# conv3 and y1 on 32-wide quarters of the TensorE array, in a four-layer convolution kernel

## The diff under test

conv3: each matmul now takes 32 rows of weights and of c2 instead of 64, the quarter that holds the two groups of its output channels (the other 32 rows of the weights were zero for them), and the loops are turned: both channel halves of one pixel quarter, then those of the other. y1: each column half is replaced by two 32-wide quarters, one for each channel half k; they are no longer summed in PSUM but lie in separate partitions, and the later product with `ews` sums them. So `y1s` holds the high part in one half of the partitions and the low part in the other, `wsum` (the bias) is non-zero in one of the two quarters only, and y1s is not cleared any more. ScalarE scales `wd` instead of VectorE. VectorE makes the low part of z's piece 2 ahead of the wait for the averages, forms `wsum * mean` while GpSimd computes the power, and multiplies by the power's result in one step behind it.

```diff
-        N_CONST = 5 + ORDER + 1
+        N_CONST = 4 + ORDER + 1
@@ gpsimd
-            nc.gpsimd.memset(as32(y1s[:, :, :]), 0.0).then_inc(const_ready, 1)
@@ scalar
             nc.scalar.copy(w3_h[:, :, :], w3t_sb[:, :, :]).then_inc(w3h_ready, 1)
+            act.wait_ge(pb_in, 16)
+            nc.scalar.mul(ew[:, GAIN_COLS], wd, L1_GAIN).then_inc(wdg_ready, 1)
...
-            act.wait_ge(y1_done, 2)
+            act.wait_ge(y1_done, 2 * KT)
@@ vector
             nc.vector.memset(zeros, 0.0).then_inc(zeros_ready, 1)
+            nc.vector.memset(wsum[:, :], 0.0).then_inc(wsum_ready, 1)
...
-            nc.vector.reduce_sum(wsum[:, :], wd, axis=AX.X).then_inc(wsum_ready, 1)
-            nc.vector.tensor_scalar(ew[:, GAIN_COLS], wd, L1_GAIN, None, ALU.mult).then_inc(wdg_ready, 1)
+            dve.wait_ge(wsum_ready, 1)
+            for h in range(2):
+                q = quad(2 * h)
+                nc.vector.reduce_sum(wsum[q, :], wd[q, :], axis=AX.X).then_inc(wsum_ready, 1)
...
             nc.vector.bn_aggr(z_mv[:, 0:2], z_st[:, :, :].rearrange("p i s -> p (i s)")).then_inc(zmv_done, 1)
+            z_low(2)
             dve.wait_ge(zavg_done, 1)
...
+            dve.wait_ge(wsum_ready, 3)
+            nc.vector.tensor_scalar(z_nm[:, :], wsum[:, :], z_gl[:, 0:1], -1.0, ALU.mult, ALU.mult).then_inc(znm_done, 1)
             dve.wait_ge(zrs_done, 1)
-            nc.vector.tensor_scalar(z_nm[:, :], z_gl[:, 0:1], z_rs[:, 0:1], -1.0, ALU.mult, ALU.mult).then_inc(znm_done, 1)
             dve.wait_ge(znm_done, 1)
-            dve.wait_ge(wsum_ready, 1)
-            nc.vector.tensor_scalar(y1_b[:, :], wsum[:, :], z_nm[:, 0:1], None, ALU.mult).then_inc(y1b_done, 1)
-            z_low(2)
+            nc.vector.tensor_scalar(y1_b[:, :], z_nm[:, :], z_rs[:, 0:1], None, ALU.mult).then_inc(y1b_done, 1)
             z_low(3)
...
-                q = quad(2 * h + 1)
-                low(y1s[q, h, :], y1[q, :], y1s[q, h, :]).then_inc(y1s_ready, 1)
+                low(y1s[rows(1 - h), h, :], y1[rows(h), :], y1s[rows(h), h, :]).then_inc(y1s_ready, 1)
@@ tensor
-            for m in range(KT):
-                for c in range(2):
-                    pe.wait_ge(c2_done, c + 1)
+            for c in range(2):
+                pe.wait_ge(c2_done, c + 1)
+                for m in range(KT):
                     for h in range(2):
-                        i = mm(ps[:, CONV3 + h * KT + m, qs(c)], w3bd[rows(h), ms(m)], c2[rows(h), qs(c)],
-                               start=(c == 0 and (m, h) != (0, 0)), stop=True, skip_group_check=True)
+                        q = quad(2 * h + m)
+                        i = mm(ps[:, CONV3 + h * KT + m, qs(c)], w3bd[q, ms(m)], c2[q, qs(c)],
+                               start=(c == 0 and (m, h) != (0, 0)), stop=True, tile_position=(q.start, 0), skip_group_check=True)
                         if c == 1:
                             i.then_inc(conv3_done, 1)
...
-            for k in range(KT):
-                for h in range(2):
-                    i = mm(ps[rows(h), Y1_BANK, :], wdt4[:, k, 0:MID], z[:, k, hs(h)], start=(k == 0), stop=(k == KT - 1))
-                    if k == KT - 1:
-                        i.then_inc(y1_done, 1)
+            for h in range(2):
+                for k in range(KT):
+                    q = quad(2 * h + k)
+                    mm(ps[q, Y1_BANK, :], wdt4[:, k, 0:QUAD], z[:, k, hs(h)], start=True, stop=True,
+                       tile_position=(0, q.start)).then_inc(y1_done, 1)
```

## The program it belongs to

```python
# layer 0, G = 4 groups, 64 middle channels, w3: (256, 16, 1, 1)
out = relu(gconv(x * m1, w1, 0)) * m2
out = relu(gconv(out, w2, 1)) * m2
z = relu(gconv(out, w3, 0) + x)
# layer 1, W_down: (8, 256)
mu, var = mean(z), var(z)                    # over all channels and pixels
xn = (z - mu) * rsqrt(var + 1e-6)
y = einsum('bchw,mc->bmhw', xn, W_down)
x = z + 0.3 * einsum('bmhw,mc->bchw', y, W_down)
# layer 2: t, p, g = projections of x; softmax(t'p) g; Wz; batch norm; + x
# layer 3: projections, Taylor sums, Wz, group norm, + x
```

## Where the time went without the edit

| what | value |
|---|---|
| time, median of 3 (lowest to highest) | 90.78 us (90.71 to 90.98) |
| profiled execution: time, span | 90.49 us, 88.7 us |
| busy: PE / DVE / ACT / POOL | 93% / 74% / 56% / 39% |
| chain that ended last: PE / DVE / DMA / ACT / issue | 78% / 7% / 5% / 4% / 2% |
| of the chain: L983 (conv3) / L1041 (y1) | 2% / 2% |
| granted TensorE clock | 9 in each of the 40 slices (full) |

### One profiled run, no edit

How to read it: one execution, slowest core, us unless ns; L and a number is a source line. 1 busy time by engine, 2 the same in 40 slices (tenths; PEclk the granted TensorE clock), 3 DMA queues, 4 the chain that set the end, 5 groups by cost and what they waited for, 6 DMA issues and landing times.

```text
span 88.7 us, 1355 instructions
## 1 busy us (share of the span) xinstructions
PE 82.8 (93%) x454; PEld 63.0 (71%) x454; DVE 65.6 (74%) x152; ACT 49.4 (56%) x95; POOL 34.6 (39%) x51
## 2 busy tenths in 40 slices
PE   6989999999999999999999999999998999998920
PEld 2322857687487788889898999998965978565710
DVE  5977993894695974999386758886599997687730
ACT  4253250895266399996894949810026554571850
POOL 6902346598207005902969542900032015020400
PEclk9999999999999999999999999999999999999999
DMA  2899000000000000000000000000000000000075
GB/s 51 304 398 381 18 0 0 0 0 0 0 4 7 0 0 0 0 0 0 7 4 0 0 0 0 0 0 7 0 0 0 0 0 0 0 4 0 0 257 216
DMA packets 2278, 3.68 MB, mean 41 GB/s; under 512 B 224, under 2 KB 1632, under 8 KB 2272
## 3 DMA queue, kind: packets, MB, share of 16 engines
q1 hardware_dynamic: 1984, 3.18, 9.8%
q10 hardware_dynamic: 288, 0.42, 1.5%
HBM read 2.55 MB, written 1.05 MB: 41 GB/s over the span
## 4 chain that ended last, share of the span: by engine, by line
PE 78%; DVE 7%; DMA 5%; ACT 4%; issue 2%; DVEq 0%; ACTq 0%
PE ps L1125 13%; PE ps L1206 10%; PE ps L1092 9%; PE ps L1107 8%; PE ps L950 6%; DMA pa<-in_pack_a 5%; PE ps L1084 4%; PE ps L993 3%; PE ps L994 3%; PE ps L999 3%; PE ps L983 2%; PE ps L939 2%; PE ps L1041 2%; DVE bn_st L809 2%; PE ps L972 2%
## 5 line engine op out<-in xcount | busy, mean ns | idle before, releaser
L760 DVE TENSOR_REDUCE nmx<-ps 128x1 f32<-128x1024 f32 x8 | 9.8, 1222 | 5.3 <-PE ps L1092 5.2
L543 ACT CAST et_h<-ps 128x512 fp32r<-128x512 f32 x16 | 8.6, 589 | 3.5 <-PE ps L1107 2.9
L644 DVE TENSOR_TENSOR et_l<-ps,et_h 128x512 fp32r<-128x512 f32 x16 | 10.2, 681 | 0.4 <-ACT et_h L543 0.4
L537 ACT ACTIVATE ex<-ps,nmx 128x1024 f32<-128x1024 f32 x8 | 9.1, 1132 | 0.0
L1107 PE MATMUL ps<-ident,ex 128*128 128x128 f32 x64 | 8.4, 274 | 0.0
L931 PE MATMUL ps<-const-bfloat16-1.0 128*128 128x512 bf16 x22 | 7.4, 479 | 0.8 <-PEq L1315 0.8
L1107 PEld LDWEIGHTS ps<-ident,ex 128*128 128x128 f32 x64 | 7.3, 140 | 1.0 <-issue 0.2
L428 POOL TENSOR_TENSOR v<-x_sb,z 128x512 f32<-128x512 f32 x4 | 5.2, 1302 | 5.1 <-ACT x_sb L549 5.0
L1084 PE MATMUL ps<-p_h,t_h 128*128 128x512 f32 x16 | 6.6, 414 | 0.0
L1092 PE MATMUL ps<-p_h,t_l 128*128 128x512 f32 x16 | 6.4, 400 | 0.0
L1092 PE MATMUL ps<-p_l,t_h 128*128 128x512 f32 x16 | 6.3, 395 | 0.0
(11 more groups left out here) (216 smaller groups left out, 203.2 us busy)
## 6 DMA issues: line engine op xcount, KB each, us to landing
x_sb<-in_x SPq DMA_DIRECT2D x2, 512.0 KB, 4.5
out<-z SPq DMA_DIRECT2D x4, 128.0 KB, 2.0
w2t_sb<-in_w2t SPq DMA_DIRECT2D x1, 384.0 KB, 5.5
w3t_sb<-in_w3t SPq DMA_DIRECT2D x1, 384.0 KB, 5.8
wz_in_sb<-in_wz3t SPq DMA_DIRECT2D x1, 256.0 KB, 6.0
out<-z SPq DMA_DIRECT2D x1, 256.0 KB, 2.6
out<-z ACTq DMA_DIRECT2D x1, 256.0 KB, 2.8
pb<-in_pack_b SPq DMA_DIRECT2D x1, 164.0 KB, 4.9
```

The costliest lines, as they stand in the source:

```text
L537: nc.scalar.activation(ex[:, i % 2, :], pair(SCORE[i]), ACT.Exp, bias=nmx[:, i:i + 1], accum_out=rsum[:, i:i + 1]).then_inc(ex_done, 1)
L543: nc.scalar.copy(et_h[:, b * HT:(b + 1) * HT, ms(i)], bank(TRANS + b).rearrange("p (j n) -> p j n", j=HT)).then_inc(eth_ready, 1)
L644: return nc.vector.tensor_tensor(dst, src, as32(high), ALU.subtract)
L760: nc.vector.tensor_reduce(nmx[:, i:i + 1], pair(SCORE[i]), axis=AX.X, op=ALU.max, negate=True).then_inc(mx_done, 1)
```

## A guess before measuring

TensorE was taken to bound the kernel from conv3 to the first gain product; 0.45 us for the averages and 0.9 for y1 make 1.35, less 0.05 for small waits, giving 89.5 us, range 89.1 to 90.2.

## Timing with the edit

The edit saved 0.97% of the run time.

| what | value |
|---|---|
| time after, median (lowest to highest) | 89.84 us (89.72 to 90.12) |
| time before, on the same chip | 90.76 us (90.71 to 90.98) |
| ratio after / before | 0.9903, 95% interval 0.9879 to 0.9927 |
| profiled execution: time, span | 89.76 us, 87.8 us |

The account below looks back on a forecast made before the run.

Parts of the forecast that it names:

- y1's matmuls in four 32-wide column quarters: Before the first gain product: y1 falls from 1.87 to 0.95 us, 0.9 us less, all of it on the path.
- The rival mechanism: In y1: four column tiles run one after another, 3.5 us, 1.6 more than now; kernel 91.9 us; slower given 0.05.
- conv3 in quarters: In conv3's matmuls: 1.96 us falls to 1.0 to 1.4 us, 0.6 to 0.95 less, not all of which counts.
- That the statistics could not start sooner: Ahead of the averages: conv3's first channel half, no earlier than now, starts VectorE's statistics, which ScalarE's square follows.
- y1s in time: Before the first gain product: y1s come about 1.1 us sooner, in time or nearly for TensorE at 25.75.
- its three terms: Ahead of y1s: averages 0.45 us sooner; a bias step of 0.21 us and a low part of z, about 0.7, leave.
- The scaling of wd: On ScalarE: it falls where ScalarE has time, and nothing hangs on it.
- the averages' term: Behind conv3: TensorE reaches the averages at 21.48, their input is ready at 20.96, so they move up only about 0.45 us.

## Review

### Why the prediction was right in direction and range, and too large in size

The forecast was 1.3 us less, 89.5 us; measured were 0.92 us less, 89.84 us against 90.76.

**The main cause: y1's matmuls in four 32-wide column quarters.** y1 fell from 1.87 to 0.99 us, on the path, directly in front of the last projections. With y1 alone put back to halves the kernel took 90.87 us, ratio to the kernel before 1.0003 (0.9979 to 1.0026); the stretch from conv3 to the first scores product grew by 0.85 us, of the 0.99 us that the whole change had taken from it. The prediction had 0.9 us, from 234 ns for a piece with two side by side and half of that with four. That step held. The rival mechanism, by which the four column tiles run one after another (3.5 us), did not occur. The Trainium skill, "TensorE: Matmul & The Clock Gate", Part 3, "Measured speedup vs the span model", reports a measured speedup of 2.38 times for three column tiles of 32, with 512 columns streamed. This trace agrees with the direction and shows four tiles at 1.89 times the speed of two (1.87 / 0.99).

**conv3: the duration was right, the worth was wrong.** The prediction put conv3 in quarters at 1.0 to 1.4 us; it took 1.16. It then said that the averages would move up by 0.45 us, from 21.48 to just behind the square's end at 20.96. They moved up by 0.09 us, from an end at 21.82 to one at 21.73. This is the term that was sized wrong, and the largest part of it is a reading: 21.48 is where the chain of waits books the first averages product, and the chain gives time to an instruction only from the end of its predecessor. The timeline has the real start:

```profile
20.76 0.20 ACT L514 ACTIVATE z_mv<-z_mv 128x1 f32<-128x1 f32 x1 [0.51 <-DVE z_mv L725]
...
21.08 0.42 PEld L1034 LDWEIGHTS ps<-z_mv,mean_w 128*128 128x128 f32 x2
21.31 0.28 PE L1034 MATMUL ps<-z_mv,mean_w 128*128 128x2 f32 x2
```

Before the change the weights were loaded from 21.08 on, beneath the last projection, and the product started at 21.31. The square had ended at 20.96. The changed kernel's product started at 21.15, 0.14 us behind its square's end at 21.01. So only 0.16 us were to be had at the start and not 0.45, and 0.07 us of them went again, as the first pair then took 0.35 us instead of 0.28; its weights were no longer loaded beneath a projection (the pair took 0.28 us in the three kernels in which they were, and 0.35 us in the four in which they were not). Of the 0.36 us between forecast and outcome, 0.17 are the reading (21.48 against 21.31), 0.14 the step from the square's end to the product, 0.05 a square that ended later, as conv3 itself started 0.05 us later, and 0.07 the longer pair, less the 0.07 by which the forecast 0.45 lay under 21.48 - 20.96. With conv3 alone put back to halves the stretch grew by 0.16 us (the kernel took 90.00 us against 89.84) for 0.80 us more in its matmuls. The rest is lost in the wait for the statistics: with one of the four pieces left out of them the stretch became 0.31 us shorter, and conv3 in quarters was then worth 0.47 us instead of 0.16; with conv3 in halves, leaving that piece out changed nothing (13.56 us both times).

**That the statistics could not start sooner was right.** The first add behind conv3 starts 1.14 us after conv3's start, before (15.70 - 14.56) and after (15.75 - 14.61), and 1.15 us with conv3 alone put back to halves. In the turned loops the last matmuls of the first channel half come behind those of both halves' first pixel quarter; whether 32-row matmuls in the old loop order would let the add start sooner was not tried.

**y1s in time: right, with a lead that was sized too large.** The prediction had y1s 1.1 us sooner, though its three terms, 0.45 us for the averages, 0.21 for a bias step and 0.7 for a low part of z, add up to 1.36. They came 0.8 us sooner (the second half at 26.24 against 27.03). The averages ended 0.09 us sooner, and with the two moved steps VectorE's `ews`, the last operation ahead of y1s, started 0.94 us sooner (23.78 against 24.72); then VectorE waited 0.17 us for ScalarE's split of y1, which before the change it did not. It still was enough: the first gain product started at 25.99 with the first half ready at 25.53. But only 0.32 us of these 0.46 were slack, as 0.14 us pass between y1s and the product even where TensorE waits for it. VectorE's order (a low part of z moved into the wait for the averages, and one bias step less behind the power) was needed for it. With the order alone put back, y1s came 0.70 us later, TensorE stood idle for 0.25 us in front of that product, the stretch grew by 0.45 us and the kernel took 90.14 us. The prediction counted the order as what brings y1s in time, and not as a gain of its own, and that held.

**The sum.** 0.85 us for y1, with VectorE's order in place, and 0.16 us for conv3 make 1.01 us, against 0.99 us measured in the stretch. Each stretch is from one profiled execution; by the medians y1 cost 1.03 us (90.87 against 89.84) and conv3 0.16, which is less than the intervals resolve. The scaling of wd on ScalarE is at 13.37 to 13.78, where ScalarE then sits idle until 15.75, and shows in no wait; it was not tried alone. Of the forecast's 1.3 us, 0.3 to 0.4 us were too much in the averages' term, which is nearly all of the miss.

### What to carry to other kernels

Before a saving is booked as far as the next input's readiness, read the consumer's own start in the timeline: the chain's time for it begins where its predecessor ends, which here was 0.17 us later than the real start (21.48 against 21.31). Then add the step from the last producer's end to the consumer's start, 0.14 us here. The same holds for the slack of an input: 0.6 us by the chain's start were 0.32 us once the real start and the step were taken. A saving ahead of a wait is worth only the distance to the chain that feeds the wait (0.16 of 0.80 us), one behind it, on a dense engine, is worth its full size (0.85 of 0.88 us), as long as the producers that had slack are moved up with it (0.45 us were lost where they were not).

### What the hardware showed beyond the expected

VectorE's low part of piece 2, moved in front of the averages, runs from 20.69 while GpSimd subtracts two tensors as well. GpSimd's pair of subtractions takes 3.01 us then (1.31 and 1.76 one by one), against 2.53 us (1.29 and 1.31) in the kernel with VectorE's old order:

```profile
19.44 3.01 POOL L401 TENSOR_TENSOR z_l<-z,z_h 128x512 fp32r<-128x512 f32 x2
...
20.69 0.63 DVE L645 TENSOR_TENSOR z_l<-z,z_h 128x512 fp32r<-128x512 f32 x1
...
22.45 0.57 POOL L404 TENSOR_TENSOR z_rs<-z_ve,mhalf 128x1 f32<-128x1 f32 x1
```

The Trainium skill, "SBUF — State Buffer", section "SBUF: two separate sides", says that a GpSimd operation that reads SBUF and a VectorE operation with two SBUF inputs take a shared pair of ports as an exclusive lock, so that the one that starts first blocks the other. The traces agree in both directions. Here GpSimd's second subtraction is 0.45 us longer beside a VectorE operation of 0.63 us. In the kernel whose statistics leave out one of the four pieces, the VectorE operation starts at 20.64, well inside GpSimd's first subtraction, and takes 0.89 us instead of 0.63. The longer subtraction cost nothing in the changed kernel, as the pair ends at 22.45, just when the power's input has come (22.36). In the kernel with three pieces in its statistics that input ended at 22.32, but the power started only at 22.62, right behind GpSimd's subtractions: this overlap would be the next thing in the way of y1s there.
